# Attention over eight images: an output tile moved to the accumulator bank, the load of x in four parts

### Which function is being tuned?

```python
# layer 0: group norm, 8 heads of 64 channels, projection, residual
xn = group_norm(x, norm_w, norm_b)
qkv = jnp.einsum('bchw,oc->bohw', xn, qkv_w).reshape(Bx * 8, 3 * 64, N)
q, k, v = jnp.split(qkv, 3, axis=1)
attn = softmax(jnp.einsum('bct,bcs->bts', q * scale, k * scale))
h = jnp.einsum('bts,bcs->bct', attn, v).reshape(Bx, Cx, Hx, Wx)
x = jnp.einsum('bchw,oc->bohw', h, proj_w) + proj_b[None, :, None, None] + x
# layer 1: one head, q and k from the same weights, residual scaled by gamma
q, k = Wq x + bq
energy = jnp.einsum('bnd,bdm->bnm', q, k)
v = jnp.einsum('ec,bcn->ben', Wv, xf) + bv[:, None]
out = gamma[0] * jnp.einsum('bcj,bij->bci', v, softmax(energy)) + x
```

### Which lines change?

The tile ("out", 0, 1) is accumulated in the first half of the `acc` bank instead of `m0`, and its groups p = 0 to 2 come ahead of the first groups with p = 3. The load of `x_mid` becomes four loads of 512 KB, one in each of heads 1 to 4, placed earlier in the head. In the last head the load of w_p[3] is issued after the inverses, and head 6's high part is taken one key tile earlier. In the prologue q and k of head 1's second half are no longer split into two steps, and maxima 1 to 6 stand later among the v tiles.

```diff
 PROLOGUE = (
-    ("qka", 1, 1), ("max", 0, 1), ("qkb", 1, 1), ("va", 4), ("max", 0, 2), ("vb", 4), ("va", 5), ("max", 0, 3), ("vb", 5),
-    ("va", 6), ("max", 0, 4), ("vb", 6), ("max", 0, 5), ("va", 7), ("max", 0, 6), ("vb", 7),
+    ("qk", 1, 1), ("va", 4), ("max", 0, 1), ("vb", 4), ("va", 5), ("max", 0, 2), ("vb", 5), ("va", 6), ("max", 0, 3), ("vb", 6),
+    ("max", 0, 4), ("va", 7), ("max", 0, 5), ("vb", 7), ("max", 0, 6),
 )
...
 TAIL = (
-    (3, 0, 2), (2, 1, 2), (3, 1, 2), (0, 0, 3), (1, 0, 3), (2, 0, 3), (3, 0, 3),
-    (0, 1, 0), (0, 1, 1), (0, 1, 2), (1, 1, 0), (1, 1, 1), (1, 1, 2), (0, 1, 3), (1, 1, 3), (2, 1, 3), (3, 1, 3),
+    (3, 0, 2), (2, 1, 2), (3, 1, 2), (0, 1, 0), (0, 1, 1), (0, 1, 2), (0, 0, 3), (1, 0, 3), (2, 0, 3), (3, 0, 3),
+    (1, 1, 0), (1, 1, 1), (1, 1, 2), (0, 1, 3), (1, 1, 3), (2, 1, 3), (3, 1, 3),
 )
+ACC_OUT = ("out", 0, 1)
...
+    if what == ACC_OUT:
+        return "acc"
...
+            if ("out", m, n) == ACC_OUT:
+                return bank["acc"][:, half(0)]
...
+                def load_x_part(k):
+
+                    if k == 0:
+                        sp.wait_ge(out_done, 16 + b * NH * 16)
+                    else:
+                        sp.wait_ge(mid_loaded, 16 * (b * KT + k))
+                    sp.dma_start(x_mid[:, k, :], image_x[:, k, :]).then_inc(mid_loaded, 16)
...
-                    if h == LAST:
-                        wait_filled(b, ("s", LAST - 1, ST - 1))
-                        load_wp(3)
                     if h:
                         store_inverses(b, h - 1)
                     if h + 2 < HEADS:
                         move_high(b, h + 2, 0)
                     if h:
                         return_inverses(b, h - 1)
+                    if h == LAST:
+                        wait_filled(b, ("s", LAST - 1, ST - 1))
+                        load_wp(3)
...
                         max_row(b, h + 1, 0)
+                    if 0 < h <= KT:
+                        load_x_part(h - 1)
+                    if h < LAST:
                         spread_denominators(b, h, 0)
...
-                    if h == 1:
-                        sp.wait_ge(out_done, 16 + b * NH * 16)
-                        sp.dma_start(x_mid[:], image_x).then_inc(mid_loaded, 16)
...
+                        if h and j == (ST - 2 if h < LAST else ST - 3):
+                            head_hi(h - 1)
                         if h == LAST and j > QT:
                             tail_hi_piece(j - QT - 1)
-                        if h and j == ST - 2:
-                            head_hi(h - 1)
...
                     if what == PROJECT[0]:
-                        dve.wait_ge(mid_loaded, 16 * (b + 1))
+                        dve.wait_ge(mid_loaded, 16 * (b + 1) * KT)
...
-                    if start and (n == 0 or m < 2):
+                    if start and what == ACC_OUT:
+                        pe.wait_ge(tail_scaled, b * (len(PIECES) - 1) + FIRST_PIECES)
+                    elif start and (n == 0 or m < 2):
                         wait_free(b, what)
```

More of the change, by code:

```diff
@@ L142, in psum_uses @@
     for what in PROLOGUE:
-        if what[0] not in ("vb", "qkb"):
-            add(({"va": "v", "qka": "qk"}.get(what[0], what[0]), *what[1:]))
+        if what[0] != "vb":
+            add(("v", what[1]) if what[0] == "va" else what)
     add(("s", 0, 0))
@@ L843, in prologue @@
                         split_v(im, what[1], 0)
-                    if what[0] in ("qk", "qkb"):
+                    if what[0] == "qk":
                         split_qk(im, *what[1:])
@@ L1455, in prologue @@
                         project_v(im, what[1], 0, range(KT // 2, KT))
[L1456 to L1460, removed]
+                    if what[0] == "qk":
+                        for k in range(KT):
                             qk_part(im, *what[1:], k)
```

### What does the profiler show before the change?

The page is one execution under the profiler, slowest core; times in us unless marked ns, Lnnn a source line. Parts: engine busy times, 40 slices in busy tenths (PEclk is TensorE's granted clock), DMA queues, the critical chain, the costliest instruction groups (busy, mean ns, idle before and its releaser), DMA issues.

```text
span 2895.6 us, 35901 instructions
## 1 busy us (share of the span) xinstructions
PE 2776.5 (96%) x11712; PEld 2195.7 (76%) x11712; DVE 2178.4 (75%) x3454; ACT 1706.1 (59%) x2251; POOL 1303.3 (45%) x1031
## 2 busy tenths in 40 slices
PE   5999999999999999999999999999999999999997
PEld 4777787777877788777887778877787777877776
DVE  5778767887778877787767887678776787767875
ACT  3677437774367743776437764477544775457743
POOL 2576016750267502674036740367313772147711
PEclk9999999999999999999999999999999999999999
DMA  8444323433244322443124441354313443134420
GB/s 307 105 103 101 102 73 98 112 82 102 73 106 112 92 84 75 106 121 95 70 80 119 104 125 39 85 131 109 112 44 86 125 112 100 44 92 123 106 59 29
DMA packets 170969, 285.54 MB, mean 99 GB/s; under 512 B 71200, under 2 KB 71328, under 8 KB 167328
## 3 DMA queue, kind: packets, MB, share of 16 engines
q1 hardware_dynamic: 170784, 283.25, 35.5%
HBM read 135.08 MB, written 28.02 MB: 56 GB/s over the span
## 4 chain that ended last, share of the span: by engine, by line
PE 89%; DMA 5%; issue 2%; DVE 2%; SPq 1%; POOL 1%; ACT 1%; POOLq 0%; DVEq 0%; ACTq 0%
PE ps_s L1424 10%; PE ps_s L1425 9%; PE ps_misc L1418 8%; PE ps_acc L1527 7%; PE ps_acc L1487 7%; PE ps_misc L1366 6%; PE ps_misc L1368 6%; PE ps_misc L1367 6%; PE ps_s L1366 4%; PE ps_s L1367 4%; PE ps_s L1368 4%; DMA w_v<-mx 3%; PE ps_acc L1688 2%; PE ps_misc L1688 2%; PE ps_acc L1679 2%
## 5 line engine op out<-in xcount | busy, mean ns | idle before, releaser
L828 ACT ACTIVATE eh<-ps_s 128x1024 fp32r<-128x1024 f32 (+1 forms) x640 | 601.9, 941 | 536.6 <-PE ps_s L1425 532.1
L1088 DVE TENSOR_REDUCE mx_half<-ps_misc 128x1 f32<-128x512 f32 x992 | 681.4, 690 | 263.8 <-PE ps_misc L1418 232.9
L1143 DVE TENSOR_TENSOR el<-ps_s,eh 128x512 fp32r<-128x512 f32 x1024 | 694.5, 682 | 38.9 <-ACT ps_s L831 38.1
L831 ACT ACTIVATE ps_s<-ps_s 128x1024 f32<-128x1024 f32 (+1 forms) x640 | 598.9, 936 | 0.0
L1424 PE MATMUL ps_s<-q_hh,k_hl 128*128 128x512 f32 x896 | 367.0, 410 | 7.7 <-DMA q_lm<-mx 4.6
L1487 PE MATMUL ps_acc<-eh,v_all 128*128 128x512 f32 x896 | 358.5, 400 | 0.0
L1425 PE MATMUL ps_s<-q_lm,k_h 65*128 65x512 f32 x896 | 356.4, 398 | 0.0
L713 POOL TENSOR_TENSOR e_add<-e_add,eh 128x512 f32<-128x512 f32 x224 | 289.0, 1290 | 74.8 <-ACT eh L828 65.7
L713 POOL TENSOR_TENSOR hf<-hf,eh 128x512 f32<-128x512 f32 x224 | 288.9, 1290 | 46.4 <-ACT eh L828 33.8
L1418 PE MATMUL ps_misc<-k_hl,q_hh 128*128 128x512 f32 x736 | 290.7, 404 | 1.4 <-DVE mx_half L1088 1.4
L1527 PE MATMUL ps_acc<-el,v_all 128*66 128x512 f32 x896 | 282.5, 397 | 0.0
(11 more groups left out here) (175 smaller groups left out, 5582.5 us busy)
## 6 DMA issues: line engine op xcount, KB each, us to landing
w_qk<-qk_hl SPq DMA_DIRECT2D x70, 512.0 KB, 4.4
w_v<-v_hl SPq DMA_DIRECT2D x22, 1024.0 KB, 5.5
x_in<-in_x SPq DMA_DIRECT2D x8, 2048.0 KB, 8.1
x_mid<-in_x SPq DMA_DIRECT2D x8, 2048.0 KB, 12.7
out<-x_mid SPq DMA_DIRECT2D x16, 1024.0 KB, 4.3
ha_other<-ha SPq DMA_DIRECT2D x112, 128.0 KB, 3.4
ha<-rden_row SPq DMA_DIRECT2D x112, 128.0 KB, 3.1
k_hl<-q_hh SPq DMA_DIRECT2D x96, 128.0 KB, 2.2
```

The source lines that it names most:

```text
L828: nc.scalar.activation(eh[i % 2][:, 0:width], src, ACT.Exp, scale=scale).then_inc(e_hi, 1)
L831: nc.scalar.activation(src, src, ACT.Exp, scale=scale).then_inc(e_full, 1)
L1088: drain(nc.vector.reduce_max(mx_half[h % 2][:, t, n : n + 1], misc(pair), AX_X), what)
L1143: low = nc.vector.tensor_tensor(el[i % 2][:, c], bank[S[j % 2]][:, c], eh[i % 2][:, c].bitcast(F32), ALU.subtract)
```

### How long did it take before?

| | before |
|---|---|
| median of three runs | 2895.0 us |
| profiled execution, its own time | 2897.4 us |
| its span, granted clock | 2895.6 us, 0.985 |
| TensorE busy | 2776.5 us (96%) |
| VectorE busy | 2178.4 us (75%) |
| ScalarE busy | 1706.1 us (59%) |
| GpSimd busy | 1303.3 us (45%) |
| load of x_mid, 2048 KB, issue to landing | 12.7 us, 8 of them |
| load of w_qk, 512 KB, issue to landing | 4.4 us, 70 of them |

### What was predicted before the run?

The prediction took TensorE to bound the kernel, busy 2776.5 of 2895.6 us. It took 40 us off for the row of maxima and 11 for the last projection, 2895 - 40 - 11 = 2844 us, range 2833 to 2862.

### Did it help?

Change in run time: -2.9%.

The changed kernel took 2813.8 us (median of four runs, 2812.28 to 2815.26) against 2895.27 us: a ratio of 0.9713 with a 95% interval of 0.9696 to 0.973, or 81.5 us less.

What follows compares the result with a forecast made beforehand.

Steps and rivals of the forecast that it cites:

- The wait for the row: Head 2 of every image: TensorE's wait for a row of maxima queued behind the x load, nearly all 40.6 us goes.
- both the four parts and the earlier issue: Load of x: four 512 KB parts, each landing in 4.4 us, issued some 9 us ahead of the row of maxima.
- The strongest way to a slower kernel: Heads carrying x parts: parts delay rows or moves, 1.9 us each, 32 times, costing 61 us; slower given chance 0.02.
- The gap at the last projection: Last projection: nine moved matmuls and earlier rows of head 6 remove a 16.7 us wait, some 11 us net.
- 0.7 us an image: Last group of the moved tile: it starts before its operand is ready, so about 0.7 us of wait returns per image.
- The prologue: Prologue: the 5.5 us wait on the accumulator's maxima probably moves to a later pair of maxima; nothing counted.

### Why was the prediction wrong: the waits were right, the clock behind them was left out?

The main cause of the 81.5 us is the place of the load of x. In the old kernel the 2 MB load was issued 3.4 us ahead of a row of maxima on the same queue, TensorE waited 40.6 us for that row in eight images, and the granted clock fell to half during each wait. With the load alone put back the kernel took 2874.7 us instead of 2813.8: 60.9 us, three quarters of the gain.

The prediction added up 40 us for that row, 11 for the tail's projection and nothing for the prologue, and came to 2844 us. The runs give about 61, 16 and 4.5. The term that failed most is the first: it holds the idle time alone and puts the slow matmuls behind the wait at nothing.

- **The wait for the row: right, but sized without the clock.** The prediction took 40 us off, the idle time as the list of waits shows it. That time went. But behind each wait the matmuls started 0.43 us apart instead of 0.23 for some 4 us, and this counts as busy time, so no list of waits shows it. With the same 11712 matmuls TensorE was busy 2776.5 us before and 2750.8 after: 25.7 us, most of the 30 us by which the predicted 2844 us missed; about 20 of them stand behind the late rows and about 6 behind the tail's waits, and the rest of the miss is mainly the prologue's wait below. With the late load put back and 20 matmuls that add zeros placed into each wait, the row still came after them in seven of eight images, the clock stayed up (0.997 against 0.988), and the kernel took 2854.5 us instead of 2874.7.

  The Trainium skill, "TensorE: Matmul & The Clock Gate", section "HAM oscillation — how this bites in real kernels", tells of a kernel whose waits for DMA drop the array's clock each time, so that the matmuls behind a wait start slow. The trace agrees: 0.50 granted behind a wait of 6.02 us.

- **Why the row came in time: the place, not the size.** The prediction named both the four parts and the earlier issue. The load left whole but issued at the new place took 2813.5 us, the same as the change; four parts at the old place took 2837.9 us, with 18.9 us of waits for rows of maxima that the changed kernel does not have. The strongest way to a slower kernel, parts that delay the rows of four heads, was seen at the old place and not at the new one; its price of 1.9 us for each of 32 parts stands in no row, and the 18.9 us come to 0.6 us a part.

- **The gap at the last projection: the step that failed in kind.** The prediction had nine moved matmuls fill a gap of 2.06 us, with head 6's rows earlier as a side effect, and a net 11 us. The rows alone close the gap: the old kernel with only the later weight load and the earlier high part took 2874.3 us against 2897.3, 23 us less: 16.7 are the wait and about 9 longer matmuls, mostly the low clock that four of the eight waits had left behind, less 3 us that another wait grew by. The moved matmuls are what costs: TensorE now comes to the tile's last group 0.63 us before its operand, 5.0 us in eight images. The prediction had 0.7 us an image; its own rows give 0.45 to 0.65, since the group's start, 1018.30 less the 2.05 us moved away, is 1016.25 and not 1016.0. With the old order back the changed kernel took 2807.0 us, 6.8 us less. So the tail is worth about 23 - 7 = 16 us, and the tile's move, which gave the change its name, is a loss. That this is of the size of the predicted 11 us is luck, as the way to it was another.

- **The prologue: a small miss.** The prediction expected the 5.5 us wait on the accumulator's maxima to move to a later pair and counted nothing. In the changed kernel that wait is gone and did not move; 0.3 us for a DMA stands at its line. No run tried the prologue alone. The other parts, added from separate runs, leave 81.5 - 61 - 16 = 4.5 us, which agrees with the 5.2 us, but the sum is not sure to a few us.

### What carries over to other kernels?

A wait of TensorE can cost more than its idle time, by the slow matmuls behind it: price it by comparing the busy time of equal work, or the granted clock in the microseconds after the wait, and not by the list of waits alone. On a queue shared by large loads and small urgent rows, look first at what is issued in the few microseconds ahead of the row; moving a load to a slack place did here what cutting it in four did not. When a change makes an operand earlier and also moves work into the gap, ask whether the first alone closes it, since the moved work is then missing from the next gap.

### What did the runs show of the hardware?

A wait of 2 us can be enough for the clock to fall, and need not be. In the kernel before, the tail's wait was 2.05 us in one image with slow matmuls behind it (timeline of TensorE):

```profile
655.05 0.63 PE L1366 MATMUL ps_misc<-k_hl,q_lm 128*128 128x512 f32 x1 [2.05 <-DMA q_hh<-head_low]
655.48 0.63 PE L1367 MATMUL ps_misc<-q_hh,q_lm 128*128 128x512 f32 x1
```

and 2.06 us in the next image, where the matmuls went on at 0.40 us. Four of the eight such waits, all of 2.0 to 2.4 us, were followed by the lower clock, and the longest was not; the eight of 4.0 to 6.0 us all were. With the four parts at the old place, 18 matmuls took 7.2 us behind a wait of 2.50 us and 4.3 us behind one of 2.99 us. What decides it is open. The same 2 MB load landed in 12.2 to 13.3 us (medians of four kernels) when issued close behind a 512 KB load, and in 8.3 us with no large load close ahead of it.
